# A four-part transformer pass on one core: token order, rows of zeros, and work put ahead of a branch

## The chip, the cores and the metric

The kernel runs on one core of one Trainium2 chip. TensorE (PE) multiplies, VectorE (DVE), ScalarE (ACT) and GpSimd (POOL) work on its results, and SyncE (SP) issues most of the transfers. The metric is the device time of one execution in microseconds. Three runs of the kernel before gave a median of 1152.88 us (1152.8 to 1152.9).

## The reference, cut to what matters

Four sequences of 1024 tokens, 128 features each, go through four layers, each followed by a layer norm:

```python
x = layernorm(x + softmax_causal(q k^T * scale - slopes * rel) v @ W_o.T)         # 16 heads of 8
x = layernorm(x + w3(gelu(h2(gelu(h1(silu(w1 x) * w2 x))))))                       # ternary weights, hidden 512
x = layernorm(x + (x + scan(1 - gate, gate * tanh(W_s val + b_s)) @ W_o.T + b_o))  # gated recurrence over a sequence
x = layernorm(x + shared(x) + expert[argmax(x @ Wg)](x))                           # geglu, 8 experts, hidden 512
```

Heads have 8 features, so a score is a short sum. The ternary weights are whole numbers times a scale; the kernel splits numbers into an upper and a lower part where one pass of TensorE would not be exact enough.

## The kernel before, in words

There are three stages, each a set of five programs, one for each engine, that wait for one another by semaphores.

**Project and attend (0 to about 517 us).** Queries and keys are split into parts, six products of parts are stacked as 48 rows (PART_ROWS) of an operand, and further rows carry what is added to a score: three rows of the position line on the key side against three rows of ones on the query side, and two rows by which the row maximum is subtracted later, on the query side, against two rows of ones on the key side. So `find_max` (L604) multiplies 51 rows (MAX_ROWS) and the scores proper (`qk`, L625) 53 (ROWS). Two heads lie in one operand, at partitions 0 and 64 (HALF), and each uses its own half of TensorE's rows. There are four operand buffers (AHEAD); `load_constants` (L289) fills the rows of ones once for each, `load` (L298) fills the rest for every piece of work by SP's queue, `store_shift` the two rows of the maximum.

**Token layers (517 to 985 us).** The rest of the attention layer, the whole second and third layer, and the shared part of the fourth run over eight groups of 512 tokens. One step is the list `TOKEN_STEP` (L825): triples of a stage, a part of it and a lag, so that one step works on a group (lag 0), the group before (lag -1), the one before that (lag -2) and the next (lag 1). All five engines run the same list in its order, each doing its own share of each entry. `Uses` numbers the uses of the four kinds of PSUM banks by that list (one bank each for "turn" and "tok", two each for "pair" and "hid") and runs two steps as a body; bodies -1 and 0, a loop over 1 and 2, bodies 3 and 4. So step t works on group t. The names in it: `attn` and `mix` transpose the attention's output and project it, `norm_mix`, `norm_down` and `norm_scan` are three layer norms in seven pieces each, `turn1`, `turn2`, `turn3` transpose what they give, `gate0`, `hid1`, `hid2`, `down` are the ternary layer, `scan_in`, `scan_mid`, `scan_out` the recurrence, `gate_s`, `down_s` the shared expert, `route` and `rank` the choice of experts. TensorE's program exists twice: with and without the lower parts of the ternary weights. DVE counts whether there are any (L1250 to L1254), TensorE sums the count over partitions (L1168), loads it to a register (L1170) and branches (L1171). With these inputs it takes the copy without lower parts.

**Experts (985 to 1149 us).** The tokens, sorted by expert, go through their expert's matrices in tiles.

In the traces, "x" is the normed group that turn1 and turn2 transpose, "group_slots" the one that turn3 transposes, "attn_t" the transposed attention, "state" the result of the scan, "hid_b" the halves of hid1's result that hid2 multiplies and "hid_whole" hid2's result.

Of the kernel before, what the change touches and what calls it, by code (L numbers as in the profile page):

```python
# [12 lines left out]
ALU = mybir.AluOpType  # L13
# [147 lines left out]
def constants():  # L161
# [4 lines left out]
    rows = np.ones((HEADS, ROWS - PART_ROWS, SEQ), np.float32)  # L166
    for n in range(3):
# [8 lines left out]
        "one_rows": bf16_bits(np.ones((3, 2, SEQ))),  # L176
# [79 lines left out]
class ScoreRows:  # L256
# [3 lines left out]
    def __init__(self, nc, ctx, n):  # L260
# [28 lines left out]
    def load_constants(self, sp, buffers):  # L289
# [3 lines left out]
        for u in buffers:  # L293
            for a in range(2):
                sp.dma_start(self.queries[u][self.of(a, PART_ROWS, MAX_ROWS), :, :],
                             self.n.ins["one_rows"]).then_inc(self.const_in[min(buffers)], 16)

    def load(self, sp, i, u):  # L298

        b, g = i // QUAD, i % QUAD  # L300
        for a in range(2):
# [11 lines left out]
            sp.dma_start(self.keys[u][self.of(a, PART_ROWS, ROWS), :, :],  # L313
# [124 lines left out]
def attend(nc, n, rows):  # L438
# [387 lines left out]
    ("norm_down", 0, -1), ("gate0", 0, 0), ("gate0", 1, 0), ("split0", 0, 0), ("norm_down", 1, -1), ("split0", 1, 0),  # L826
    ("gate0", 2, 0), ("gate0", 3, 0), ("gate_s", 0, -2), ("norm_down", 2, -1), ("split0", 2, 0), ("split0", 3, 0),
    ("gate_s", 1, -2), ("norm_down", 3, -1), ("attn", 0, 1), ("norm_down", 4, -1), ("gate_s", 2, -2),
    ("gate_s", 3, -2), ("hid1", 0, 0), ("rank", 0, -2), ("norm_down", 5, -1), ("norm_down", 6, -1),
    ("scatter", 0, -2), ("down_s", 0, -2), ("turn2", 0, -1), ("mix", 0, 1), ("norm_mix", 0, 1), ("norm_mix", 1, 1),  # L830
    ("norm_mix", 2, 1), ("hid1", 1, 0), ("scan_in", 0, -1), ("norm_mix", 3, 1), ("norm_mix", 4, 1),
    ("norm_mix", 5, 1), ("hid1", 2, 0), ("scan_mid", 0, -1), ("norm_mix", 6, 1), ("hid1", 3, 0), ("take", 0, 2),
    ("scan_out", 0, -1), ("hid2", 0, 0), ("norm_scan", 0, -1), ("norm_scan", 1, -1), ("norm_scan", 2, -1),
    ("turn1", 0, 1), ("norm_scan", 3, -1), ("norm_scan", 4, -1), ("norm_scan", 5, -1), ("norm_scan", 6, -1),
    ("hid2", 1, 0), ("hid2", 2, 0), ("turn3", 0, -1), ("hid2", 3, 0), ("route", 0, -1), ("down", 0, 0),
# [8 lines left out]
class Uses:  # L844
# [20 lines left out]
    def bodies(self, eng, task, absent, links=None):  # L865


        def body(b):
# [7 lines left out]
            for stage, m, r in self.tasks:  # L876
# [30 lines left out]
def token_layers(nc, n):  # L907
# [3 lines left out]
    with ExitStack() as ctx:  # L911
# [843 lines left out]
```

## Time and profile before

| | |
|---|---|
| median of three runs | 1152.88 us |
| the profiled execution | 1150.7 us, span of its trace 1148.9 us |
| granted TensorE clock, mean over the span | 0.909 of full |
| PE busy | 948.7 us (83% of the span) |
| DVE busy | 831.6 us (72%) |
| ACT busy | 557.9 us (49%) |
| POOL busy | 314.0 us (27%) |

The time of the execution is 1.8 us longer than the span, which runs from the first to the last instruction. A busy share is an average over three stages that differ: what bounds one is read in that stage. In the timeline each row has the start, the duration, the engine, the line, the operation with what it writes and reads, and in brackets how long the engine was idle before it and what it then waited for. "PEq" and "DVEq" stand for the sequencers of PE and DVE.

### The profile page before, as it was taken

What the parts mean: (1) busy time and instruction counts of PE and PEld (TensorE: products, weight loads), DVE (VectorE), ACT (ScalarE), POOL (GpSimd) and SP (SyncE); (2) the same over time, 40 slices, a digit from 0 to 9 for tenths busy, and PEclk for the clock granted to TensorE, in tenths of its full rate; (3) what the DMA queues carried; (4) which work ended last, traced back from release to release, by engine and by line L of the source; (5) the groups of instructions that cost most, each with busy time, mean ns of one, the idle gap of its engine ahead of it and who ended that gap; (6) DMA issues with size and microseconds to landing.
All of it is one profiled execution on the core that took longest, in us unless ns stands there. A gap on an engine that the chain in (4) does not pass through costs nothing. (4 is left out here: it accounts for less than half of the span.)

```text
span 1148.9 us, 23280 instructions
## 1 busy us (share of the span) xinstructions
PE 948.7 (83%) x6922; PEld 585.1 (51%) x6923; DVE 831.6 (72%) x2174; ACT 557.9 (49%) x861; POOL 314.0 (27%) x446
## 2 busy tenths in 40 slices
PE   6699999899989999882878787878788875389993
PEld 4333434344434433222657676767666664268882
DVE  5897999799969989693466868666686654366774
ACT  5206776666757777771544243434344331154441
POOL 5402222122222222240332313233141310223323
PEclk9658999999989999995989899989898996699997
DMA  4510111101110110145000000000000000412210
GB/s 160 192 72 4 36 38 37 40 24 36 36 34 26 35 32 3 29 126 202 10 10 1 29 1 29 1 28 17 11 19 1 19 15 5 166 34 66 68 46 28
DMA packets 30681, 50.69 MB, mean 44 GB/s; under 512 B 7448, under 2 KB 20248, under 8 KB 30192
## 3 DMA queue, kind: packets, MB, share of 16 engines
q1 hardware_dynamic: 27760, 42.51, 11.3%
q0 software_dynamic: 2816, 6.84, 1.7%
q8 instruction: 59, 0.97, 0.3%
q14 instruction: 46, 0.38, 0.1%
HBM read 33.84 MB, written 15.23 MB: 43 GB/s over the span
## 5 line engine op out<-in xcount | busy, mean ns | idle before, releaser
L708 ACT ACTIVATE probs<-ps_score 128x1024 f32<-128x1024 f32 (+3 forms) x384 | 290.6, 814 | 173.6 <-PE ps_score L625 172.3
L730 DVE TENSOR_REDUCE row_max<-ps_ring 128x1 f32<-128x512 f32 (+2 forms) x448 | 265.2, 645 | 36.5 <-PE ps_ring L604 24.7
L604 PE MATMUL ps_ring<-k_rows,q_rows 51*128 51x512 bf16 (+3 forms) x768 | 216.8, 355 | 21.1 <-DVE row_max L730 8.3
L583 POOL TENSOR_SCALAR_AFFINE_SELECT probs<-probs 128x256 f32<-128x256 f32 x256 | 105.2, 417 | 355.3 <-ACT probs L708 352.6
L642 PE MATMUL ps_out<-probs,v_quad 128*16 128x512 f32 (+3 forms) x1536 | 165.5, 504 | 1.2 <-POOL probs L583 0.6
L625 PE MATMUL ps_score<-q_rows,k_rows 53*128 53x512 bf16 (+3 forms) x768 | 151.0, 338 | 15.9 <-issue 7.7
L604 PEld LDWEIGHTS ps_ring<-k_rows,q_rows 51*128 51x128 bf16 x768 | 65.5, 95 | 188.1 <-DVE row_max L730 111.6
L1080 PE MATMUL ps_pair<-x_t,upper_parts 128*128 128x512 f32 x288 | 94.2, 423 | 21.6 <-DVE gated L1304 8.0
L730 DVE TENSOR_REDUCE row_max_late<-ps_ring 128x2 f32<-128x256 f32 (+2 forms) x192 | 103.8, 594 | 6.5 <-PE ps_ring L610 4.9
L610 PE MATMUL ps_ring<-mask 64*128 64x64 bf16 x1024 | 98.1, 197 | 0.0
L610 PEld LDWEIGHTS ps_ring<-mask 64*128 64x128 bf16 x1024 | 84.4, 101 | 24.5 <-issue 7.7
L1043 POOL TENSOR_TENSOR hid_a<-gated,hid_a 128x512 fp32r<-128x512 f32 x32 | 40.4, 1286 | 176.9 <-ACT hid_a L1193 176.9
L1080 PEld LDWEIGHTS ps_pair<-x_t,upper_parts 128*128 128x128 f32 x288 | 56.1, 199 | 42.2 <-DVE gated L1304 10.9
L1080 PE MATMUL ps_hid<-hid_b,upper_parts 128*128 128x512 f32 x256 | 74.4, 444 | 0.9 <-ACT hid_b L1216 0.7
L625 PEld LDWEIGHTS ps_score<-q_rows,k_rows 53*128 53x128 bf16 x768 | 50.4, 94 | 47.7 <-ACT probs L708 26.0
L1080 PE MATMUL ps_hid<-hid_a,upper_parts 128*128 128x512 f32 x256 | 70.5, 415 | 3.2 <-ACT hid_a L1193 1.7
L1221 ACT ACTIVATE hid_whole<-ps_hid,sb_sh 128x512 f32<-128x512 f32 x32 | 22.0, 688 | 85.3 <-PE ps_hid L1080 85.3
L1046 POOL TENSOR_TENSOR hid_b<-unsplit,hid_b 128x512 fp32r<-128x512 f32 x32 | 42.2, 1322 | 66.8 <-ACT hid_b L1216 66.7
L1080 PEld LDWEIGHTS ps_hid<-hid_b,upper_parts 128*128 128x128 f32 x256 | 53.8, 218 | 12.8 <-ACT hid_b L1216 1.1
L1487 POOL DMA_INDIRECT out<-expert_normal,expert_out_ids x40 | 38.3, 958 | 79.0 <-DVE expert_normal L244 69.9
L1080 PEld LDWEIGHTS ps_hid<-hid_a,upper_parts 128*128 128x128 f32 x256 | 47.9, 191 | 18.7 <-issue 3.4
L1033 POOL DMA_INDIRECT slots<-group_slots,slot_at x32 | 31.3, 979 | 89.6 <-DVEq L1369 64.0
(184 smaller groups left out, 1548.9 us busy)
## 6 DMA issues: line engine op xcount, KB each, us to landing
qk_parts<-probs SPq DMA_DIRECT2D x8, 768.0 KB, 5.7
expert_rows<-slots SPq DMA_DIRECT2D x40, 128.5 KB, 2.1
sb_e<-in_e SPq DMA_DIRECT2D x2, 2048.0 KB, 11.9
q_rows<-qk_parts SPq DMA_DIRECT2D x32, 96.0 KB
k_rows<-qk_parts SPq DMA_DIRECT2D x32, 96.0 KB
q_rows<-qk_parts SPq DMA_DIRECT2D x32, 64.0 KB
k_rows<-qk_parts SPq DMA_DIRECT2D x32, 64.0 KB
x_g<-in_x SPq DMA_DIRECT2D x8, 256.0 KB, 3.1
```

The source lines that it names most:

```text
L583: pool.affine_select(out=tile, in_=tile, compare_op=ALU.is_ge, fill=0.0, base=0, pattern=[[0, 2], [1, P]], channel_multiplier=-1).then_inc ...
L604: last = pe.matmul(out, q_rows[u][row(a, 0, MAX_ROWS), pair, qb * P:(qb + 1) * P], k_rows[u][row(a, 0, MAX_ROWS), pair, k0:k0 + nk], start ...
L610: last = pe.matmul(out[:, at:at + HALF], mask[row(a, 0, HALF), h, :], mask[row(a, 0, HALF), 2, 0:HALF], start=False, stop=h == 1)
L625: last = pe.matmul(ps_score[:, 2 * pair + a, span(s):GROUP], k_rows[u][row(a, 0, ROWS), pair, kb * P:(kb + 1) * P], q_rows[u][row(a, 0, RO ...
L642: last = pe.matmul(ps_out[32 * j:32 * j + VCOLS, span(s):GROUP], v_quad[u % 2][:, kb, j * VCOLS:(j + 1) * VCOLS], probs[:, s % (LAG + 1), ...
L708: act.activation(probs[:, s % (LAG + 1), 2 * pair:2 * pair + 2, span(s):GROUP], ps_score[:, 2 * pair:2 * pair + 2, span(s):GROUP], ACT.Exp ...
L730: dve.tensor_reduce(out, ps_ring[:, place[1], 0:len(heads) * nk].rearrange("p (m k) -> p m k", k=nk), axis=AX.X, op=ALU.max).then_inc(ring ...
L1033: pool.indirect_dma_start(n.slots[:, :], bass.IndirectOffsetOnAxis(slot_at[:, k:k + 1], 0), slots[:, k, :], None).then_inc(scattered, 16)
L1043: pool.tensor_tensor(hid_a[:, 1, m, :], gated[:, m % 2, :], hid_a[:, 0, m, :].bitcast(F32), ALU.subtract).then_inc(gated_split, 1)
L1046: pool.tensor_tensor(hid_b[:, 1, m, :], unsplit[:, m % 2, :], hid_b[:, 0, m, :].bitcast(F32), ALU.subtract).then_inc(hid_split, 1)
L1080: last = pe.matmul(out, (upper, lower)[weight][k][at], x[part], start=start and i == 0, stop=stop and i == len(parts) - 1)
L1487: pool.indirect_dma_start(n.out[:, :], bass.IndirectOffsetOnAxis(out_ids[:, k:k + 1], 0), normal[:, k, :], None).then_inc(scattered, 16)
```

## The change

There are three parts. First, both score operands are filled to 64 rows: `find_max` multiplies 62 and `qk` 64, the added rows being zeros. The zeros come from a table beside the ones, once for each buffer, by two more transfers per buffer; the three rows of the line that `load` brings for every piece of work are now without the two rows of ones that came with them.

Second, in the list of the token step `turn3` and `route` of a group stand a step later, behind the first and the fourth part of `gate0`, and three entries change places: `scan_mid` with the middle of `norm_mix`, `scan_out` with the first part of `hid2`, `turn1` with the second part of `hid2`.

Third, a method `Uses.opening` runs the first group's entries up to `mix` on PE and DVE ahead of the branch, and the bodies leave them out. The sum of the flags goes to another PSUM bank, and DVE's other preparations stand behind the copy of the transposed attention.

```diff
-MAX_ROWS = PART_ROWS + 3
-ROWS = MAX_ROWS + 2
+LINE_ROWS = 3
 HALF = 64
+ROWS = HALF
+MAX_ROWS = ROWS - 2
...
+    filler = np.ones((ROWS - PART_ROWS, 2, SEQ), np.float32)
+    filler[LINE_ROWS:MAX_ROWS - PART_ROWS] = 0.0
...
                 sp.dma_start(self.queries[u][self.of(a, PART_ROWS, MAX_ROWS), :, :],
-                             self.n.ins["one_rows"]).then_inc(self.const_in[min(buffers)], 16)
+                             self.n.ins["one_rows"][0:MAX_ROWS - PART_ROWS]).then_inc(self.const_in[min(buffers)], 16)
+                sp.dma_start(self.keys[u][self.of(a, PART_ROWS + LINE_ROWS, ROWS), :, :],
+                             self.n.ins["one_rows"][LINE_ROWS:ROWS - PART_ROWS]).then_inc(self.const_in[min(buffers)], 16)
...
-            sp.dma_start(self.keys[u][self.of(a, PART_ROWS, ROWS), :, :],
+            sp.dma_start(self.keys[u][self.of(a, PART_ROWS, PART_ROWS + LINE_ROWS), :, :],
...
-    ("norm_down", 0, -1), ("gate0", 0, 0), ("gate0", 1, 0), ("split0", 0, 0), ("norm_down", 1, -1), ("split0", 1, 0),
+    ("norm_down", 0, -1), ("gate0", 0, 0), ("turn3", 0, -2), ("gate0", 1, 0), ("split0", 0, 0), ("norm_down", 1, -1),
...
-    ("hid2", 1, 0), ("hid2", 2, 0), ("turn3", 0, -1), ("hid2", 3, 0), ("route", 0, -1), ("down", 0, 0),
+    ("hid2", 2, 0), ("hid2", 3, 0), ("down", 0, 0),
...
+    def opening(self, task, absent, end):
+
+        missed = {}
+        for stage, m, r in self.tasks:
+            if r == 2:
+                for kind, (at, count) in missed.items():
+                    absent(kind, at, count)
+                missed.clear()
+                task(-1, r, stage, m)
+                if stage == end:
+                    return
...
+            uses.opening(task, absent, "mix")
             pe.wait_ge(flagged, 1)
-            pe.matmul(ps_turn[:, 0:1], w["ones"][:, :], flag[:, 0:1], start=True, stop=True).then_inc(flags_summed, 1)
+            pe.matmul(ps_hid[:, 0, 0:1], w["ones"][:, :], flag[:, 0:1], start=True, stop=True).then_inc(flags_summed, 1)
...
-            link(dve.tensor_copy(n.ends[:, GROUP_TILES - 1, :], w["region_starts"][:, :]))
             link(dve.tensor_scalar(flags[:, :], n.lower_ends[:, :, :].rearrange("p s k -> p (s k)"), 0.0, None, ALU.not_equal))
             dve.tensor_reduce(flag[:, 0:1], flags[:, :], axis=AX.X, op=ALU.max).then_inc(flagged, 1)
-            dve.wait_ge(flags_summed, 1)
-            dve.tensor_copy(flag_count[:, :], ps_turn[:, 0:1]).then_inc(flagged, 1)
...
+            uses.opening(task, absent, "mix")
+            link(dve.tensor_copy(n.ends[:, GROUP_TILES - 1, :], w["region_starts"][:, :]))
...
+            dve.wait_ge(flags_summed, 1)
+            dve.tensor_copy(flag_count[:, :], ps_hid[:, 0, 0:1]).then_inc(flagged, 1)
+            uses.bodies(dve, task, absent, links, opened="mix")
```

**TensorE at the opening of the token layers.** Before, from the sum of the flags (reading sb_ones) to the first transposes of the normed group; sb_eye is the identity, sb_wo_t the attention's output matrix:

```order
L1168 MATMUL ps_turn<-flag,sb_ones 128x1
L1170 TENSOR_LOAD flag_count
L1170 ISA x2
L1171 COMPARE_AND_BRANCH
L1059 MATMUL ps_turn<-sb_eye,attn 128x128 x4
L1066 MATMUL ps_tok<-sb_wo_t,attn_t 128x128 x4
L1059 MATMUL ps_turn<-sb_eye,x 128x128 x4
```

The same place of the changed kernel:

```order
L1083 MATMUL ps_turn<-sb_eye,attn 128x128 x4
L1090 MATMUL ps_tok<-sb_wo_t,attn_t 128x128 x4
L1193 MATMUL ps_hid<-flag,sb_ones 128x1
L1195 TENSOR_LOAD flag_count
L1195 ISA x2
L1196 COMPARE_AND_BRANCH
L1083 MATMUL ps_turn<-sb_eye,x 128x128 x4
```

The transposes and the projection of the first group moved from behind the branch to the front of the flags' sum; the next work behind the branch is now turn1.

**TensorE around the scan's projection, in the loop's body.** Before, from the third and fourth part of hid1 (reading hid_a) to turn1; sb_ws_t is the matrix of scan_mid and the rows that read hid_b are hid2:

```order
L1080 MATMUL ps_hid<-hid_a,upper_parts 128x512 x8
L1143 REGISTER_ALU
L1144 MATMUL ps_pair<-val,sb_ws_t 128x512
L981 REGISTER_ALU
L1080 MATMUL ps_hid<-hid_a,upper_parts 128x512 x8
L981 REGISTER_ALU
L1066 MATMUL ps_tok<-sb_wo_t,state 128x128 x4
L981 REGISTER_ALU
L1080 MATMUL ps_hid<-hid_b,upper_parts 128x512 x3
L1136 REGISTER_ALU
L1080 MATMUL ps_hid<-hid_b,upper_parts 128x512 x5
L1115 REGISTER_ALU
```

The same place of the changed kernel, from the fourth part of hid1 on:

```order
L1104 MATMUL ps_hid<-hid_a,upper_parts 128x512 x8
L1005 REGISTER_ALU
L1104 MATMUL ps_hid<-hid_b,upper_parts 128x512 x3
L1160 REGISTER_ALU
L1104 MATMUL ps_hid<-hid_b,upper_parts 128x512 x5
L1005 REGISTER_ALU
L1090 MATMUL ps_tok<-sb_wo_t,state 128x128 x4
L1104 MATMUL ps_hid<-hid_b,upper_parts 128x512 x8
L1139 REGISTER_ALU
L1083 MATMUL ps_turn<-sb_eye,x 128x128 x4
```

The first part of hid2 moved ahead of the scan's projection (the matmul that reads state), and the second part ahead of turn1.

**TensorE from the end of a step into the next.** Before; sb_wg is the matrix of route, sb_w_t that of down, and the row that reads x_t and upper_parts into ps_pair is gate0 of the next step:

```order
L1059 MATMUL ps_turn<-sb_eye,group_slots 128x128 x4
L981 REGISTER_ALU
L1080 MATMUL ps_hid<-hid_b,upper_parts 128x512 x8
L981 REGISTER_ALU
L1066 MATMUL ps_turn<-sb_wg,x_t 128x8 x8
L981 REGISTER_ALU
L1138 REGISTER_ALU
L1066 MATMUL ps_tok<-sb_w_t,hid_whole 128x128 x16
L1080 MATMUL ps_pair<-x_t,upper_parts 128x512 x4
```

The changed kernel, from the last part of hid2:

```order
L1104 MATMUL ps_hid<-hid_b,upper_parts 128x512 x8
L1005 REGISTER_ALU
L1162 REGISTER_ALU
L1090 MATMUL ps_tok<-sb_w_t,hid_whole 128x128 x16
L1148 REGISTER_ALU
L1104 MATMUL ps_pair<-x_t,upper_parts 128x512 x4
L1083 MATMUL ps_turn<-sb_eye,group_slots 128x128 x4
L1005 REGISTER_ALU
L1104 MATMUL ps_pair<-x_t,upper_parts 128x512 x4
```

The transposes of group_slots left the gap between two parts of hid2 and stand behind the first part of gate0; the eight small matmuls of route, which stood in front of down, follow behind gate0's fourth part.

## Rows read from the trace of the kernel before

**Rows 1.** busy time by windows: length, then PE, PEld, DVE, ACT, POOL, clock, DMA, GB/s

```profile
100.00:200.00 100.00, 96.02 (x989) 38.88 (x986) 90.81 (x177) 71.47 (x100) 27.18 (x66) 1.00 0.10 32
674.00:726.00 52.00, 42.67 (x234) 35.20 (x233) 36.65 (x113) 20.66 (x33) 15.07 (x13) 0.97 0.05 16
```

**Rows 2.** waits of the whole run: us in total, times, longest us

```profile
PE ps_tok L1066 <- DVE state L1328: 32.5, 8, 5.3
...
PE ps_turn L1059 <- PEq L1165: 9.2, 3, 8.2
```

**Rows 3.** timeline, opening of the second stage: start us, us, [idle before <-releaser]

```profile
520.27 0.17 DVE L1252 TENSOR_REDUCE flag<-flags 128x1 f32<-128x12 f32 x1
...
529.34 1.08 PE L1059 MATMUL ps_turn<-sb_eye,attn 128*128 128x128 f32 x4 [8.20 <-PEq L1165]
...
531.37 2.07 PE L1066 MATMUL ps_tok<-sb_wo_t,attn_t 128*128 128x128 f32 x8 [0.95 <-DVEq L1369]
...
539.64 1.08 PE L1059 MATMUL ps_turn<-sb_eye,x 128*128 128x128 f32 x4 [6.20 <-DVE x L244]
```

**Rows 4.** timeline, second half of the steady step 674.24 to 725.76

```profile
701.41 2.41 PE L1080 MATMUL ps_hid<-hid_a,upper_parts 128*128 128x512 f32 x8
...
702.39 0.69 ACT L1228 ACTIVATE activ<-ps_pair,sb_b_s 128x512 f32<-128x512 f32 x1
...
705.28 1.26 POOL L1046 TENSOR_TENSOR hid_b<-unsplit,hid_b 128x512 fp32r<-128x512 f32 x1 [1.41 <-ACT hid_b L1216]
...
705.39 1.69 DVE L1324 TENSOR_TENSOR val<-activ 128x512 f32<-128x512 f32 x1
...
707.12 1.51 DVE L1328 TENSOR_TENSOR_SCAN state<-kept,val 128x512 f32<-128x512 f32 x1
...
708.78 1.62 PE L1066 MATMUL ps_tok<-sb_wo_t,state 128*128 128x128 f32 x6 [4.96 <-DVE state L1328]
...
712.96 0.60 PE L1059 MATMUL ps_turn<-sb_eye,x 128*128 128x128 f32 x4
...
718.16 0.63 PE L1059 MATMUL ps_turn<-sb_eye,group_slots 128*128 128x128 f32 x4 [0.93 <-DVE group_slots L244]
...
720.48 1.85 PE L1066 MATMUL ps_turn<-sb_wg,x_t 128*128 128x8 f32 x16
...
722.18 3.82 PE L1066 MATMUL ps_tok<-sb_w_t,hid_whole 128*128 128x128 f32 x32
```

**Rows 5.** timeline, start of the same step on PE

```profile
676.72 2.14 PE L1080 MATMUL ps_pair<-x_t,upper_parts 128*128 128x512 f32 x8 [0.41 <-DVE gated L1304]
...
679.80 0.50 PE L1080 MATMUL ps_pair<-x_t,upper_parts 128*128 128x512 f32 x1 [0.94 <-DVE gated L1304]
```

**Rows 6.** timeline, PE's scan projections in step 1 and step 7

```profile
604.94 1.22 PE L1066 MATMUL ps_tok<-sb_wo_t,state 128*128 128x128 f32 x8 [2.33 <-DVE state L1328]
...
912.38 1.44 PE L1066 MATMUL ps_tok<-sb_wo_t,state 128*128 128x128 f32 x8 [2.41 <-DVE state L1328]
```

**Rows 7.** busy time by windows, in the first stage

```profile
85.00:90.00 5.00, 5.00 (x31) 1.97 (x31) 4.83 (x9) 3.62 (x5) 2.39 (x6) 0.50 0.06 22
...
46.00:97.00 51.00, 47.81 (x277) 20.17 (x281) 45.61 (x86) 6.58 (x10) 3.20 (x8) 0.50 0.21 76
```

**Rows 8.** page, costliest groups: busy us, mean ns | idle before, first stage's matmuls and loads

```profile
L604 PE MATMUL ps_ring<-k_rows,q_rows 51*128 51x512 bf16 (+3 forms) x768 | 216.8, 355 | 21.1 <-DVE row_max L730 8.3
...
L625 PE MATMUL ps_score<-q_rows,k_rows 53*128 53x512 bf16 (+3 forms) x768 | 151.0, 338 | 15.9 <-issue 7.7
L604 PEld LDWEIGHTS ps_ring<-k_rows,q_rows 51*128 51x128 bf16 x768 | 65.5, 95 | 188.1 <-DVE row_max L730 111.6
...
L610 PEld LDWEIGHTS ps_ring<-mask 64*128 64x128 bf16 x1024 | 84.4, 101 | 24.5 <-issue 7.7
```

**Rows 9.** timeline, SyncE's queue ahead of the first stage's loop, and PE's first find_max there

```profile
45.27 4.72 SPq L295 DMA_DIRECT2D q_rows<-in_one_rows  x6
...
69.35 0.28 PE L604 MATMUL ps_ring<-k_rows,q_rows 51*128 51x128 bf16 x1
```

More of the change, by code:

```diff
@@ L165, in constants @@
     line = -(slopes[:, None] * np.arange(SEQ, dtype=np.float32)[None, :]).astype(np.float32)
-    rows = np.ones((HEADS, ROWS - PART_ROWS, SEQ), np.float32)
-    for n in range(3):
+    rows = np.ones((HEADS, LINE_ROWS, SEQ), np.float32)
+    for n in range(LINE_ROWS):
         rows[:, n] = (bf16_bits(line).astype(np.uint32) << 16).view(np.float32)
         line = line - rows[:, n]
+    filler = np.ones((ROWS - PART_ROWS, 2, SEQ), np.float32)
+    filler[LINE_ROWS:MAX_ROWS - PART_ROWS] = 0.0
     r = np.arange(P)
@@ L175, in constants @@
         "key_rows": bf16_bits(rows),
-        "one_rows": bf16_bits(np.ones((3, 2, SEQ))),
+        "one_rows": bf16_bits(filler),
         "mask": bf16_bits(half_masks()),
@@ L825 @@
 TOKEN_STEP = (
[L826 to L829 removed]
+    ("norm_down", 0, -1), ("gate0", 0, 0), ("turn3", 0, -2), ("gate0", 1, 0), ("split0", 0, 0), ("norm_down", 1, -1),
+    ("split0", 1, 0), ("gate0", 2, 0), ("gate0", 3, 0), ("route", 0, -2), ("gate_s", 0, -2), ("norm_down", 2, -1),
+    ("split0", 2, 0), ("split0", 3, 0), ("gate_s", 1, -2), ("norm_down", 3, -1), ("attn", 0, 1), ("norm_down", 4, -1),
+    ("gate_s", 2, -2), ("gate_s", 3, -2), ("hid1", 0, 0), ("rank", 0, -2), ("norm_down", 5, -1), ("norm_down", 6, -1),
     ("scatter", 0, -2), ("down_s", 0, -2), ("turn2", 0, -1), ("mix", 0, 1), ("norm_mix", 0, 1), ("norm_mix", 1, 1),
[L831 to L833 removed]
+    ("norm_mix", 2, 1), ("hid1", 1, 0), ("scan_in", 0, -1), ("hid1", 2, 0), ("scan_mid", 0, -1), ("norm_mix", 3, 1),
+    ("norm_mix", 4, 1), ("norm_mix", 5, 1), ("norm_mix", 6, 1), ("hid1", 3, 0), ("take", 0, 2), ("hid2", 0, 0),
+    ("scan_out", 0, -1), ("norm_scan", 0, -1), ("norm_scan", 1, -1), ("norm_scan", 2, -1), ("hid2", 1, 0),
     ("turn1", 0, 1), ("norm_scan", 3, -1), ("norm_scan", 4, -1), ("norm_scan", 5, -1), ("norm_scan", 6, -1),
[L835 removed]
+    ("hid2", 2, 0), ("hid2", 3, 0), ("down", 0, 0),
 )
@@ L863, in bank, with bodies @@
         return self.place[stage, m, r % 2][1] % BANKS[BANK_OF[stage]]
-    def bodies(self, eng, task, absent, links=None):
+    def opening(self, task, absent, end):
[8 more added lines that the diff above has]
+                    return
+            elif stage in BANK_OF:
+                kind = BANK_OF[stage]
+                at, count = missed.get(kind, (self.before(-1, r, stage, m), 0))
+                missed[kind] = at, count + 1
+    def bodies(self, eng, task, absent, links=None, opened=None):
         def body(b):
@@ L874, in give_up @@
                 missed.clear()
-            for stage, m, r in self.tasks:
+            tasks = self.tasks
+            if isinstance(b, int) and b == -1 and opened:
+                tasks = tasks[tasks.index((opened, 0, 2)) + 1:]
+            for stage, m, r in tasks:
                 if not isinstance(b, int) or 0 <= 2 * b + r < GROUPS:
@@ L1172, in _ @@
                 lower_parts = True
-                uses.bodies(pe, task, absent)
+                uses.bodies(pe, task, absent, opened="mix")
             with pe.Else():
                 lower_parts = False
-                uses.bodies(pe, task, absent)
+                uses.bodies(pe, task, absent, opened="mix")
         @block.scalar
```

9 lines of the change are left out of this document (4 added, 5 removed).

## The prediction

> **What bounds the kernel now.** I first read busy time by windows. In the steady attention (100 to 200 us) PE is busy 96.02 of 100 us and DVE 90.81, at the full clock: a change there must shorten PE's work. In a steady step of the token layers (674 to 726 us) no engine is near its limit: PE has 42.67 of 52 us and DVE 36.65 [rows 1]. So the step is bound by waits of PE, its busiest engine. The list of waits names the largest there: PE's projection of the scan's state waits 32.5 us in 8 places, up to 5.3 us; and one wait of 8.2 us belongs to PE's own sequencer [rows 2]. The timeline shows where: the 8.20 us lie behind the branch, between the flags' sum and the first transposes [rows 3]; the scan's wait recurs in every step, 4.96 us in the one that I follow [rows 4], 2.33 in step 1 and 2.41 in step 7 [rows 6]. Five steps (2 to 6) are steady, with the same pattern. The experts' stage isn't touched.
>
> **The opening.** Before, DVE's flags are reduced at 520.44, the flags' sum on PE ends 8.20 us ahead of 529.34, so at 521.14, then come the branch's 8.20 us, the attention's transposes (1.08), a wait of 0.95 for DVE's copy, the projection (2.07, until 533.44), and a wait of 6.20 for DVE's norm, up to turn1 at 539.64 [rows 3]. After, the transposes start at about 520.5, and the projection ends at 520.5 + 1.08 + 0.95 + 2.07 = 524.6. The flags' sum takes about 0.6 (521.14 less 520.5), until 525.2, and the branch as long as before: 533.4. DVE's norm now runs during the branch. It took 539.64 - 533.44 = 6.2, and from 524.6 on, with the flag's copy ahead of it, it is done by about 531.5. So the branch is late, not the norm, and turn1 starts at 533.4: **-6.2**. DVE's moved preparations stand between its copy and the flag's copy, and lie beside PE's projection. If the fetch behind the branch is shorter the norm is the limit, -8; if it grows as much as was hidden, 0.
>
> The Trainium skill ("Runtime: NRT & Kernel Launch", section "Instruction fetch mechanics") says that a taken branch out of the prefetched pages makes the engine wait for a fetch of the target. By that the wait doesn't vanish and is only given company, as in the sum above; the 8.20 us of this trace agree. Had the branch itself become free, the sum would be lower by the 1.9 us to 531.5.
>
> **A steady step, second half.** Before: hid1's last part ends at 703.82 (701.41 + 2.41). PE then waits for state until 708.78, and the projection, the first part of hid2 (4.18 us together; the step's mean clock of 0.97 [rows 1] leaves about 3 us at half clock, and I put them here, behind the wait) lead to turn1 at 712.96; then hid2's second and third part end at 717.23, so about 1.9 us each; 0.93 us of waiting for DVE, turn3 (0.63), hid2's last part, route (1.85), and down at 722.18 [rows 4].
>
> After, hid2's first part follows hid1's last at 703.82. Its last matmul needs POOL's split of hid_b, which ends at 705.28 + 1.26 = 706.54: it ends at about 706.8, with about 1 us of waiting left. Meanwhile ACT's tanh is done at 702.39 + 0.69 = 703.08, and DVE, without the norm's pieces in front, needs 1.69 + 1.51: state is ready at 706.3, instead of 708.63, before PE wants it. The projection takes about 1.2, as in step 1 [rows 6], until 708.0; hid2's second part until 709.9. turn1 needs the norm pieces, now behind the scan: 706.3, the 2.3 us of small instructions between 703.08 and 705.39, and 1.1 for the last piece, so about 709.8 to 710.4; I take 710.1. With 0.4 for turn1 and twice 1.9, hid2 ends at 714.3; down then waits for ACT's last part (0.69 and about 0.3 on the way) until 715.3, since route no longer covers it. 715.3 against 722.18 is -6.9; I take **-6.8**.
>
> **The next step's start.** turn3 and route (0.63 + 1.85 = 2.48) now stand among gate0's parts, where PE waits 0.41 and 0.94 us for DVE [rows 5]. If they fill these, 2.48 - 1.35 = **+1.1**. If DVE, which gets turn3's subtraction and route's six small instructions there, delays gate0 as much again, +2.5; below nothing it can't fall. Net of a steady step: -5.7.
>
> **All steps.** Steps 2 to 6: 5 x -5.7 = -28.5. Step 1 had a wait of 2.33 instead of 4.96, so -6.8 + 2.6 = -4.2, and no turn3 of an earlier group at its start. Step 7 had 2.41: -6.8 + 2.6 + 1.1 = -3.1. The step after gets turn3 and route in front of its gate_s: +2.5. Step 0 has no scan: 0. Together **-33.3**.
>
> **The rows of zeros.** No matmul gets more columns or comes twice. The page gives 355 ns for find_max with 51 rows and 338 for qk with 53: more rows, not more time. The loads of weights are 95 ns with 51 rows and 101 ns for another line with 64 [rows 8]. If the 6 ns were the rows' and all 2 x 768 loads were on the path, this would cost 9.8 us; a load mostly lies beside a matmul. The other bound is the clock: between 46 and 97 us it is 0.50, though PE is busy 47.81 of 51 us, all 5.00 from 85 to 90 [rows 7], and at 100 it is 1.00. If fuller columns of the array changed that, DVE, busy 45.61 of these 51 us, would still leave at most 5.4 us. I know no row in which rows alone change the clock or a duration, so I take **0**, with -5.4 and +9.8 as ends. SyncE's issues ahead of the loop double from six in 4.72 us to twelve: 4.7 us later in that queue, and the first find_max is at 69.35, 19 us after the issues' end at 49.99 [rows 9]. I take these as hidden; they would cost 4.7 if the queue were full until then. Each later load brings two rows of ones less.
>
> The Trainium skill ("TensorE: Matmul & The Clock Gate", section "Step-by-step: what each phase is for") says that loading weights takes time by columns and that rows don't matter. The 6 ns between the two lines are small against that, but not nothing. By that rule the zeros cost 0, by the rows at most those 9.8 us.
>
> **Sum.** -6.2 - 33.3 = -39.5 against the profiled execution's 1150.7: 1111.2. The median of the runs shown lies 2.2 us above that execution, so 1113.4; I say **1113**. By its own terms (each step by 1 us, opening -8 to 0) the likeliest case lies between 1106 and 1121.
>
> **Rivals.** *The zeros raise the clock.* For it: the low clock with a busy PE in rows 7. Against it: DVE is nearly as busy there. With 5.4 us at the start and as much at most in later low stretches, about 8 less: 1105. *The wait moves to DVE.* The scan now goes ahead of the norm, whose end turn1 needs, the scan's own norm starts behind that, and route's instructions stand between gate0's products; POOL's splits run beside them, and one small instruction already stretched there. For it: hid2's first part still waits for POOL, which waits for ACT [rows 4]. Against it: DVE has 15 us free in a step [rows 1]. Half of the steps' gain, 16.7, is lost: 1130. *The opening pays nothing*, since the fetch behind the branch grows as the work ahead of it, or the projection waits for weights: 1119.6. *Slower: the 62 and 64 rows make matmuls longer.* One mechanism, at L604 and L625, on PE, which bounds the attention. If their 216.8 and 151.0 us [rows 8] grew as the rows (62/51 and 64/53), that is 47 + 31 = 78 us, of which PE's free 4% (some 17 us of 417) takes a part: +61, 1174. It decides from 39.5 us / 1536 matmuls = 26 ns each. Against it: the 355 and 338 ns above.
>
> **How the numbers follow.** My forecast 0.53, the clock in attention 0.16, the wait on DVE 0.18, no gain at the opening 0.05: all faster, 0.92. The slower rival 0.06. Losses that just cancel the gain 0.02: within 0.2% (2.3 us, about what a measurement of this kernel can tell from no change). The range reaches to the two larger rivals on either side, from 1101 to 1133; what it leaves out is the slower rival and the outer half of these two.
>
> **What would show it.** In the profile after: turn1 of the first group about 6 us earlier, with a wait for PE's sequencer in front of it and none for DVE; the wait for state at the scan's projection gone or under 1 us, with the clock full through hid2; a steady step 5.7 us shorter; hid2's first part waiting about 1 us for POOL's split, and down about 1 us for ACT; gate0's waits gone, turn3 and route in their place. The attention's end moves by less than 5 us and find_max's mean by less than 10 ns. A wait for DVE above 2 us at turn1 or gate0, or an attention that is over 10 us shorter or longer, would make the forecast wrong.

## The result, and the profile after

The changed kernel takes 1099.32 us (median of 4 runs, 1096.99 to 1101.73) against 1152.84 for the kernel before (4 runs): the ratio is 0.9537, with a 95% interval of 0.9513 to 0.9562. The forecast was 1113, with a range of 1101 to 1133. The direction and the likeliest mechanism held; the gain is 53.5 us instead of 39.9, and the time lies 1.7 us below the range. Two further sets of runs gave 1098.56 (0.9536, 0.9518 to 0.9555) and 1097.77 us (0.9552, 0.9526 to 0.9577).

The profiled execution took 1096.99 us with a span of 1095.2; that of before 1150.7 and 1148.9. The two traces divide the 53.7 us between the spans as follows. A place is the start of the named work on PE, if nothing else is said.

| stretch | before | after | difference | forecast |
|---|---|---|---|---|
| first stage, to DVE's first instruction of the second | 518.23 | 511.46 | -6.8 | 0 |
| opening, from there to gate0 | 24.00 | 18.03 | -6.0 | -6.2 |
| step 0, to down | 30.93 | 28.15 | -2.8 | 0 |
| step 1, down to down | 45.30 | 41.24 | -4.1 | -4.2 |
| steps 2 to 6 | 259.96 | 226.31 | -33.7 | -28.5 |
| step 7 | 46.26 | 43.71 | -2.6 | -3.1 |
| to the experts' first matmul | 69.23 | 70.72 | +1.5 | +2.5 |
| experts | 154.99 | 155.58 | +0.6 | 0 |

**Opening.** The timeline after, from the attention's transposes to those of the normed group, answers [rows 3]:

```profile
513.79 1.11 PE L1083 MATMUL ps_turn<-sb_eye,attn 128*128 128x128 f32 x4 [3.28 <-DVEq L1387]
...
523.03 1.11 DVE L247 TENSOR_SCALAR x<-summed_x,moments,rs 128x128 f32<-128x128 f32 x4
...
526.90 1.08 PE L1083 MATMUL ps_turn<-sb_eye,x 128*128 128x128 f32 x4 [8.74 <-PEq L1189]
```

DVE's norm of the first group is done at 523.03 + 1.11 = 524.14, and PE's next work behind the branch starts at 526.90: the wait for its sequencer (8.74 us, 8.20 before) is still there, and now the norm runs beside it.

**A steady step.** Windows of two steps after, with PE, PEld, DVE, ACT, POOL and the clock; they answer the second of [rows 1]:

```profile
603.00:648.00 45.00, 40.75 (x228) 33.03 (x227) 36.20 (x113) 20.54 (x33) 15.17 (x13) 1.00 0.06 19
...
648.00:693.00 45.00, 40.86 (x227) 33.02 (x227) 36.21 (x113) 20.53 (x33) 14.86 (x13) 1.00 0.06 19
```

PE is busy for 40.8 of 45 us, at a clock of 1.00; before it was 42.67 of 52, at 0.97. PE's rows of the second of these windows and the start of the next step answer [rows 4, 5]:

```profile
676.02 2.39 PE L1104 MATMUL ps_hid<-hid_a,upper_parts 128*128 128x512 f32 x8
...
679.84 0.50 PE L1104 MATMUL ps_hid<-hid_b,upper_parts 128*128 128x512 f32 x1 [0.76 <-ACT hid_b L1241]
...
681.41 0.50 PE L1104 MATMUL ps_hid<-hid_b,upper_parts 128*128 128x512 f32 x1 [0.38 <-POOL hid_b L1070]
...
681.75 1.05 PE L1090 MATMUL ps_tok<-sb_wo_t,state 128*128 128x128 f32 x8
...
684.51 0.66 PE L1083 MATMUL ps_turn<-sb_eye,x 128*128 128x128 f32 x4
...
689.61 0.60 PE L1090 MATMUL ps_tok<-sb_w_t,hid_whole 128*128 128x128 f32 x3 [0.78 <-ACT hid_whole L1246]
...
694.20 0.60 PE L1083 MATMUL ps_turn<-sb_eye,group_slots 128*128 128x128 f32 x4
...
698.07 1.85 PE L1090 MATMUL ps_turn<-sb_wg,x_t 128*128 128x8 f32 x16
```

hid2's first part waits 0.76 us for ACT and 0.38 for POOL's split. The projection of the state at 681.75 waits for nothing, and lasts 1.05 us for its eight records instead of 2.05 (of which [rows 4] show six). turn1 follows hid2's second part at once, down waits 0.78 us for ACT, and turn3 and route stand at 694.20 and 698.07, among gate0. From hid1's last part to down it is 689.61 - 676.02 = 13.59 us; before, 722.18 - 701.41 = 20.77 [rows 4].

**The products with more rows.** The page's groups after answer [rows 8]:

```profile
L609 PE MATMUL ps_ring<-k_rows,q_rows 62*128 62x512 bf16 (+3 forms) x768 | 215.3, 353 | 21.6 <-DVE row_max L735 8.4
...
L609 PEld LDWEIGHTS ps_ring<-k_rows,q_rows 62*128 62x128 bf16 x768 | 65.3, 95 | 186.3 <-DVE row_max L735 110.0
...
L630 PE MATMUL ps_score<-q_rows,k_rows 64*128 64x512 bf16 (+3 forms) x768 | 149.5, 335 | 15.3 <-issue 7.2
```

353 ns (355 before), 95 ns (95) and 335 ns (338): here the added rows made neither the matmuls nor the loads longer.

### The profile page after: what moved, and what is told of

Same layout as the page of the kernel before. It is cut to its first block and busy times, and to the rows that moved or that the text cites. A ratio compares the mean times of both kernels' runs of the same rounds, so it can differ in the third digit from the quotient of the medians.

```text
span 1095.2 us, 23286 instructions
## 1 busy us (share of the span) xinstructions
PE 930.1 (85%) x6922; PEld 571.8 (52%) x6923; DVE 828.2 (76%) x2174; ACT 557.0 (51%) x861; POOL 315.3 (29%) x446
## 5 line engine op out<-in xcount | busy, mean ns | idle before, releaser
L609 PE MATMUL ps_ring<-k_rows,q_rows 62*128 62x512 bf16 (+3 forms) x768 | 215.3, 353 | 21.6 <-DVE row_max L735 8.4
L647 PE MATMUL ps_out<-probs,v_quad 128*16 128x512 f32 (+3 forms) x1536 | 162.4, 495 | 1.2 <-ACT out_rows L702 0.7
L609 PEld LDWEIGHTS ps_ring<-k_rows,q_rows 62*128 62x128 bf16 x768 | 65.3, 95 | 186.3 <-DVE row_max L735 110.0
L630 PE MATMUL ps_score<-q_rows,k_rows 64*128 64x512 bf16 (+3 forms) x768 | 149.5, 335 | 15.3 <-issue 7.2
L1104 PE MATMUL ps_hid<-hid_b,upper_parts 128*128 128x512 f32 x256 | 67.8, 403 | 9.2 <-ACT hid_b L1241 5.7
L630 PEld LDWEIGHTS ps_score<-q_rows,k_rows 64*128 64x128 bf16 x768 | 50.4, 94 | 45.9 <-ACT probs L713 25.4
L1104 PEld LDWEIGHTS ps_hid<-hid_b,upper_parts 128*128 128x128 f32 x256 | 46.3, 188 | 24.5 <-ACT hid_b L1241 9.1
L1604 ACT ACTIVATE expert_hid_t<-expert_ps_h 128x512 f32<-128x512 f32 x40 | 23.9, 598 | 63.7 <-PE expert_ps_h L1546 63.7
```

Source lines behind the costliest of these rows:

```text
L609: last = pe.matmul(out, q_rows[u][row(a, 0, MAX_ROWS), pair, qb * P:(qb + 1) * P], k_rows[u][row(a, 0, MAX_ROWS), pair, k0:k0 + nk], start ...
L630: last = pe.matmul(ps_score[:, 2 * pair + a, span(s):GROUP], k_rows[u][row(a, 0, ROWS), pair, kb * P:(kb + 1) * P], q_rows[u][row(a, 0, RO ...
L647: last = pe.matmul(ps_out[32 * j:32 * j + VCOLS, span(s):GROUP], v_quad[u % 2][:, kb, j * VCOLS:(j + 1) * VCOLS], probs[:, s % (LAG + 1), ...
L1104: last = pe.matmul(out, (upper, lower)[weight][k][at], x[part], start=start and i == 0, stop=stop and i == len(parts) - 1)
```

## The experiments

Every kernel was timed beside the kernel before, and each ratio is against that. Single runs of one changed kernel lie 1 to 7 us apart, those of before up to 12 (1146 to 1159 us in one set); a ratio's interval is some 0.1 to 0.3% to either side.

**Each part alone.** First only the zeros, whose lines are cut here to the numbers of rows:

```diff
+LINE_ROWS = 3
+ROWS = HALF
+MAX_ROWS = ROWS - 2
```

> The rows of zeros alone, on the kernel before. Theory A (the 62 and 64 rows bring the clock to 1.00 earlier in the attention and shorten its later low stretches): about 1146 us, 7 us less than before; the clock is 1.00 from about 90 us on instead of 98, less than 14 us of low clock between 200 and 500 us, the second stage starts at about 511.5. Theory B (the rows do nothing, the 6.8 us of the profiled execution are the chance of one execution): a median within 2 us of before, single runs on both sides, and a second stage that starts near 518.2 on average. Slower by up to 9.8 us if a weight load costs by rows.

1147.58 us, ratio 0.9981 (0.9969 to 0.9993): a small gain, nearer to 2 us than to 7.

Then the other two parts together, with 51 and 53 rows:

```diff
-ROWS = HALF
-MAX_ROWS = ROWS - 2
+MAX_ROWS = PART_ROWS + 3
+ROWS = MAX_ROWS + 2
```

> The changed kernel with 51 and 53 rows, without the zeros: token order and opening alone. Theory A: about 1106 us, 7 more than the changed kernel, the second stage starts at 518.2. Theory B: 1099 to 1101, with the changed kernel's spread of 4.7 us over its runs. By my forecast's other terms, as measured in the profile after (-6.0 opening, -2.8, -4.1, -33.7, -2.6, +1.5 for the steps), -46 to -47 us against before.

1103.12 us, 0.9585 (0.9566 to 0.9603). Nearly all of the gain needs no zeros.

The token order alone (the table `TOKEN_STEP` of the changed kernel in the kernel before):

> The other token order alone, on the kernel before. By the forecast's terms -33.3 us (1119.6); by the profile after -41.6 (1111), the 2.8 of step 0 included, if those come from the order; 1114 if they come from the opening. Steady steps of 45.4 us instead of a mean of 52.0, no wait for state above 1 us, the clock 1.00 in steps 2 to 6. Attention unchanged, second stage from 518.2.

1110.09 us, 0.9649 (0.9623 to 0.9675), 40.3 us less than before. Its steady steps take 45.3 us on average (52.0 before), the projection of the state waits for nothing in steps 1 to 7, and the clock is 1.00 throughout steps 2 to 6.

The opening alone (`uses.opening(task, absent, "mix")` ahead of the branch, the list as before):

> The opening alone, on the kernel before. Forecast -6.2 us (1146.7), turn1 of the first group 15.4 us after the stage's first instruction instead of 21.4; a wait of about 8.7 us for PE's sequencer in front of it. If step 0's 2.8 us in the profile after (its low clock at 565 to 568 us gone) come from an earlier start, -9. The rival, that the branch's wait grows by what stands ahead of it: 0.

1143.73 us, 0.9945 (0.9927 to 0.9963): -6.3 us by the ratio (4.3 to 8.4 by its interval), with turn1 at 16.48 us after the stage's first instruction instead of 21.41, which is -4.9 in this one profile; its wait for the sequencer was 9.78 us there. So the opening's term holds within that. Step 0 took 30.06 us, as long as in other kernels with the old order (29.6 to 30.9); with the new order 28.0 to 29.8, on average 1.5 us less. So its gain goes with the order.

**The two halves of the order.** First, only the moves around the scan (that of scan_mid is left out of the lines here):

```diff
-    ("scan_out", 0, -1), ("hid2", 0, 0), ("norm_scan", 0, -1), ("norm_scan", 1, -1), ("norm_scan", 2, -1),
+    ("hid2", 0, 0), ("scan_out", 0, -1), ("norm_scan", 0, -1), ("norm_scan", 1, -1), ("norm_scan", 2, -1), ("hid2", 1, 0),
...
-    ("hid2", 1, 0), ("hid2", 2, 0), ("turn3", 0, -1), ("hid2", 3, 0), ("route", 0, -1), ("down", 0, 0),
+    ("hid2", 2, 0), ("turn3", 0, -1), ("hid2", 3, 0), ("route", 0, -1), ("down", 0, 0),
```

> Of the token order only the moves around the scan (scan_mid, scan_out, turn1), on the kernel before; turn3 and route stay at the step's end. The wait for state goes, but turn3 needs the scan's norm, which starts no earlier by as much, so I expect a wait of about 3 us at turn3: down comes about 2.5 us earlier than before, a steady step is 48.5 to 49.5 us instead of 52.0 and the time about 1132 to 1136. If the two halves of the order don't depend on each other, -6.7 less what turns_only gives.

1166.29 us, 1.0135 (1.0103 to 1.0166): **slower than before, by 1.35% or some 15 us**. My expectation had the wait, but not its size nor what follows it. The timeline of one of its steady steps:

```profile
712.14 1.13 PE L1066 MATMUL ps_tok<-sb_wo_t,state 128*128 128x128 f32 x8
...
721.01 1.11 DVE L244 TENSOR_SCALAR group_slots<-summed_x,moments,rs 128x128 f32<-128x128 f32 x4
...
722.27 0.91 PE L1059 MATMUL ps_turn<-sb_eye,group_slots 128*128 128x128 f32 x4 [4.85 <-DVE group_slots L244]
...
722.83 3.50 PE L1080 MATMUL ps_hid<-hid_b,upper_parts 128*128 128x512 f32 x8
```

The projection of the state waits for nothing. But DVE reaches the scan's norm only after the mix's norm, and turn3, which stands between two parts of hid2, now waits 4.85 us for it: as long as the scan's projection did before. The part of hid2 behind that wait takes 3.50 us for its eight matmuls, against 2.10 for the same part in the kernel before, and the step 54.5. Windows from down to down, of this step and of the one followed before (length, PE, PEld, DVE, ACT, POOL, clock):

```profile
673.39:727.87 54.48, 45.03 (x229) 36.82 (x230) 36.31 (x113) 20.00 (x32) 14.86 (x13) 0.93 0.05 16
```

```profile
670.66:722.18 51.52, 42.19 (x230) 34.72 (x230) 36.65 (x113) 20.67 (x34) 15.07 (x13) 0.97 0.05 16
```

PE is idle for 9.45 us in the one and 9.33 in the other: the waits only changed places. The step is longer by PE's busy time, at a clock of 0.93 instead of 0.97. The clock's part in that is not shown, since other steps of the kernel before have 0.93 and 42 to 44 us of busy time.

Then, only turn3 and route at the next step's start (their new places are left out here):

```diff
-    ("hid2", 1, 0), ("hid2", 2, 0), ("turn3", 0, -1), ("hid2", 3, 0), ("route", 0, -1), ("down", 0, 0),
+    ("hid2", 1, 0), ("hid2", 2, 0), ("hid2", 3, 0), ("down", 0, 0),
```

> Of the token order only turn3 and route at the next step's start, on the kernel before. The wait for state (about 5 us) and the low clock behind it stay. At the step's end 0.93 + 0.63 + 1.85 us go, about 0.8 for ACT at down come, and 1.0 at the next start: -1.6 per steady step, about 50.4, and 1142 in all. If the halves are independent, the two single gains add up to the 40.3 us of the whole order; by my theory they give some 25, and the rest belongs to the pair.

1143.45 us, 0.9929 (0.9904 to 0.9954); a steady step takes 51.1 us. The wait for state and the one for ACT are both in its rows:

```profile
705.42 2.04 PE L1066 MATMUL ps_tok<-sb_wo_t,state 128*128 128x128 f32 x8 [4.96 <-DVE state L1328]
...
717.36 2.83 PE L1066 MATMUL ps_tok<-sb_w_t,hid_whole 128*128 128x128 f32 x23 [0.78 <-ACT hid_whole L1221]
```

So one half loses 15 us, the other gains 8, and both together gain 40: the scan's moves need turn3 out of the way.

**What the branch's wait is.** First the experts' 4 MB of tables behind the token loop's loads:

```diff
...
             load(GROUPS // 2 - 1, 1)
+            for k, table in n.expert_w.items():
+                sp.dma_start(table[:, :, :], n.ins[k]).then_inc(n.experts_in, 16)
```

> The changed kernel with the experts' 4 MB of tables issued behind the token loop's loads, some 270 us later, instead of just ahead of the branch. My theory on the branch's 8.74 us (a fetch of instructions that queues behind those transfers, 11.9 us long and issued 5 us before it): the wait falls below 3 us, turn1 follows DVE's norm at 524.2 less the same offset, about 12.7 us after the stage's first instruction instead of 15.4, and the time falls by 2.7 us. Rival (a fixed cost of the jump): 8.7 us and no gain.

1100.17 us, 0.9542 (0.9522 to 0.9561): no gain, and my theory fell. The wait behind the branch without those transfers:

```profile
529.79 1.09 PE L1082 MATMUL ps_turn<-sb_eye,x 128*128 128x128 f32 x4 [8.16 <-PEq L1188]
```

8.16 us, against 7.96, 8.24 and 8.74 in three profiles of the changed kernel. Then the two copies exchanged, so that the used one stands straight behind the branch:

```diff
-            with pe.If(count > 0):
-                lower_parts = True
+            with pe.If(count < 1):
+                lower_parts = False
```

> The changed kernel with the two copies of TensorE's program exchanged: the copy without lower parts, which these inputs use, stands right behind the branch, so that no jump is taken. If the 8.2 to 8.7 us are the price of the jump, PE's sequencer is back within 2 us, turn1 waits for DVE's norm instead, about 13 us after the stage's first instruction instead of 14.7 to 15.4, and the time falls by 2 to 2.7 us to about 1096. If they are the price of reading the count into a register, nothing changes. The jump over the other copy at the token layers' end lies beside the 16 us in which the experts' first tile waits for its transfer; if it doesn't, the tail of 70.7 us grows by up to 8.

1097.28 us, 0.9537 (0.9518 to 0.9557). The opening's rows:

```profile
512.33 1.80 DVE L1275 TENSOR_SCALAR flags<-lower_ends 128x12 f32<-128x12 f32 x1 [0.33 <-PEq L447]
...
523.89 1.11 DVE L247 TENSOR_SCALAR x<-summed_x,moments,rs 128x128 f32<-128x128 f32 x4
...
525.15 1.08 PE L1083 MATMUL ps_turn<-sb_eye,x 128*128 128x128 f32 x4 [6.13 <-DVE x L247]
```

PE now waits for DVE's norm, 6.13 us, and turn1 stands 12.82 us after DVE's first instruction instead of 14.6 to 15.4. The branch has a row of its own on PE's sequencer (times it ran: shortest, median and longest ns, first and last start); the changed kernel, then this one:

```profile
L1196 PEldq COMPARE_BRANCH  x1: 6649/6649/6649, 519.3 to 519.3; - x1
```

```profile
L1196 PEldq COMPARE_BRANCH  x2: 88/2085/4082, 520.1 to 921.8; - x2
```

The jump to the other copy took 6.65 us, going straight on 0.09. So most of the price is the jump's. Of the 8.74 us before turn1 the other 2.1 are the count's way through DVE into the register ahead of the branch (1.1) and what the sequencer does behind it (1.0). Over the 15 profiles in which the jump is taken it lasted 5.5 to 7.4 us; without the 4 MB beside it 5.47, so those are at most a small part of it. The jump over the other copy now comes at the token layers' end, where it takes 4.08 us; from the last down to the end of the span it is 226.1 us, 226.3 in the changed kernel, so it costs nothing to be seen there. The time can't be told from the changed kernel's.

GpSimd's zeroing, moreover, behind the flags:

```diff
+            pool.wait_ge(flagged, 1)
             pool.memset(padding, 0.0).then_inc(zeroed, 1)
```

> As the run before, and GpSimd's zeroing of the padding (1.81 us) waits for the flags, so that it no longer runs beside DVE's first instruction, which took 1.80 us there and 0.17 otherwise. The attention's transposes start 1.6 us earlier after the stage's first instruction (about 0.8 instead of 2.3), and all that hangs on them too: 1094.5. If the zeroing then delays DVE's copy of the transposed attention or its preparations as much, no gain.

1096.13 us, 0.9523 (0.9504 to 0.9542). DVE's first instruction takes 0.17 us instead of 1.80, with the zeroing behind it:

```profile
513.36 0.17 DVE L1276 TENSOR_SCALAR flags<-lower_ends 128x12 f32<-128x12 f32 x1 [0.33 <-PEq L447]
...
513.79 1.81 POOL L1073 MEMSET hid_whole<- 128x2056 f32 x1 [3.30 <-DVE flag L1277]
```

turn1 stands at 11.26 us. Both steps work in the trace, some 3.4 to 4.2 us together from the stage's first instruction to turn1; the time is the lowest median so far, but the intervals overlap, so that the gain in time is not shown.

**What the zeros do.** The changed kernel again, and two variants of the kernel before that take the zeros apart, one with the zeros in the score product alone, one with the transfers alone:

> The changed kernel itself, again, beside the three others of this set on one chip. If the attention's 6.8 us in its first profile were half chance (the clock's first rise at 90 us, against 92 to 98 in the five other kernels profiled, whatever their rows), its rise is now later than 90 us in the profile and its second stage starts at 513 to 516; the median is then 1099 to 1101. If the rows cause all of it, 511.5 again.

1098.56 us, as said above; the first rise of the clock at 91 us, the second stage from 512.86.

```diff
-                    last = pe.matmul(out, q_rows[u][row(a, 0, MAX_ROWS), pair, qb * P:(qb + 1) * P],
+                    last = pe.matmul(out, q_rows[u][row(a, 0, PART_ROWS + LINE_ROWS), pair, qb * P:(qb + 1) * P],
```

> Zeros in the score product alone: qk multiplies 64 rows, find_max still 51; otherwise the kernel before. Theory A1 (rows in either product keep the clock up in the steady attention, where both run): the low clock between 110 us and the stage's end falls from 17 us to 10 to 14 and the time by 1 to 2 us. Theory A2 (what counts is find_max, which runs alone when the low stretches begin): 17 us and no change. Theory B (nothing in the rows): no change in either and none in the run with zeros in both.

1149.83 us, 0.9975 (0.9957 to 0.9994), with 17.1 us of low clock (clock at half) between 110 us and the stage's end.

```diff
+                sp.dma_start(self.keys[u][self.of(a, ROWS, HALF), :, :],
+                             self.n.ins["one_rows"][0:HALF - ROWS]).then_inc(self.const_in[min(buffers)], 16)
```

> The kernel before with the six and twelve constant transfers of the changed one, into rows that no product reads, and with 51 and 53 rows multiplied. If the zeros' gain (2.8 us, 17 us of low clock to 10) came from the shifted start and not from the rows, it is seen here too; by the rows' theory the low clock stays at 17 us and the time within 1 us of before.

1150.56 us, 0.9992 (0.9978 to 1.0007), 17.1 us of low clock: the transfers cost and bring nothing that can be told from the noise.

Then side by side on one chip:

> The changed kernel, as the measure for the two beside it on the same chip: 1097 to 1100, low clock between 110 us and the end of the first stage 10.2 to 10.3 us as in the six profiles of kernels with zeros in both products.

> The changed kernel without the zeros (51 and 53 rows). If the zeros are worth what the low clock says, 7 us at half clock that fall away, it is 3 to 4 us slower than the changed kernel in the same set, with 17 us or more of low clock. If the 2 to 5 us seen so far, against other runs of before, are the spread of single runs, less than 1.5 us.

> The changed kernel with find_max cut back to 51 rows; the score product keeps its 64. If find_max's rows carry the effect alone, as the run with zeros in the score product only suggests, this equals the changed kernel without zeros: 17 us of low clock and 3 to 4 us slower than the changed kernel. If both products count, 10 to 17 us and 1 to 3.

1097.77 us (0.9552, 0.9526 to 0.9577), 1100.31 (0.9572, 0.9546 to 0.9599) and 1099.02 (0.9561, 0.9538 to 0.9585). The order is the expected one, 2.5 us from end to end instead of 3 to 4, and the intervals overlap. The low clock is 13.6, 10.2 and 17.1 us: the second against the expectation. Windows show where it lies; before, after, and the two profiles of the kernel without zeros, in this order (the clock is the third number from the end):

```profile
215.00:235.00 20.00, 15.17 (x153) 5.85 (x150) 14.13 (x27) 9.05 (x15) 5.66 (x14) 0.91 0.14 45
325.00:345.00 20.00, 15.80 (x132) 5.49 (x125) 12.28 (x23) 8.01 (x14) 6.04 (x15) 0.74 0.13 44
```

```profile
215.00:235.00 20.00, 16.02 (x165) 6.89 (x160) 14.41 (x28) 10.69 (x16) 4.60 (x11) 0.83 0.14 44
325.00:345.00 20.00, 16.23 (x181) 7.87 (x181) 15.59 (x32) 11.28 (x17) 4.60 (x11) 0.91 0.14 44
```

```profile
215.00:235.00 20.00, 16.17 (x171) 6.72 (x171) 15.14 (x30) 9.95 (x17) 5.39 (x13) 0.91 0.14 45
325.00:345.00 20.00, 15.83 (x119) 5.40 (x120) 11.87 (x21) 7.09 (x13) 5.43 (x13) 0.66 0.14 44
```

```profile
215.00:235.00 20.00, 15.93 (x175) 6.70 (x171) 15.37 (x29) 10.01 (x16) 5.67 (x14) 0.91 0.14 45
325.00:345.00 20.00, 15.91 (x171) 6.71 (x170) 15.19 (x29) 10.01 (x16) 5.39 (x13) 0.91 0.14 45
```

The clock falls to half near 220 and 330 us in every kernel, for 3 to 14 us. Over all profiles, by windows of 1 us between 110 us and the stage's end, the low clock is 10.2 to 13.7 us with zeros in both products (8 profiles, mean 11.1) and 10.2 to 24.0 without zeros in find_max (10 profiles, mean 17.8; one of them at 10.2). By an estimate, 6.7 us at half clock are 3.3 us of time where PE is the limit, and the three comparisons of times gave 2.2, 2.5 and, between sets, about 5. The profiles have a third measure: DVE's first instruction of the second stage stands at 511.5 to 514.9 us in the eight with zeros in both products (mean 513.0) and at 514.8 to 519.0 in the ten others (517.0). So the zeros gain some 2 to 5 us, 4 by the profiles. That the clock is how they do it fits these means but is not shown: one kernel without zeros has as little low clock as those with them. Whether find_max alone carries it stays open: qk_zeros gained as much time as both, but its one profile has 17.1 us of low clock and its second stage at 517.0.

**One step further.** The next group's attention transposes in front of down, beside the straight branch and the late zeroing:

```diff
-("gate_s", 1, -2), ("norm_down", 3, -1), ("attn", 0, 1), ("norm_down", 4, -1),
+("gate_s", 1, -2), ("norm_down", 3, -1), ("norm_down", 4, -1),
...
+    ("hid2", 2, 0), ("hid2", 3, 0), ("attn", 0, 2), ("down", 0, 0),
```

> A version beyond the change: the straight branch and the late zeroing, and the next group's attention transposes moved from between gate_s's parts to the front of down, where PE waits 0.78 us for ACT's last part of hid2. PE's 0.6 us then fill that wait, and DVE's copy (0.69 us) leaves the stretch where gate_s waits 1.15 us for it: 0.6 us less in each of six steps, a steady step of 44.8 and 1093 in all. If gate_s's wait grows by as much as is taken from in front of it, no gain over 1096.

1096.24 us, 0.9533 (0.9507 to 0.9559); steady steps of 44.9 to 46.0 us (44.9 to 45.4 in the changed kernel). No gain: down's wait of 0.78 us for ACT is gone, and gate_s's wait for DVE is 1.60 us instead of 1.15, so the wait filled in one place came back in part in another.

## Why the prediction was right, and where it was wrong

In the traces the gain was 14 us larger than the sum's 39.5, and three terms of that sum make up the difference: the steady steps, "5 x -5.7 = -28.5", measured -33.7; the rows of zeros, taken as 0, with which the first stage ended 6.8 us earlier; and step 0, taken as 0, measured -2.8. The mechanism of the steps and of the opening held; these sizes failed. The steps' term went by one step, whose own gain came out too small in the sum and which had the least to gain of the five; the other two terms were put at nothing.

**The opening** was right: -6.2 forecast, -6.0 in the trace, -6.3 alone (-4.9 in that kernel's profile). The work moved ahead of the branch, the wait stayed, and DVE's norm fits beside it. The Trainium skill ("Runtime: NRT & Kernel Launch", section "Instruction fetch mechanics") says that a taken branch to a page that isn't prefetched waits for its fetch. The pair of runs agrees: the branch takes 6.65 us where the jump is taken and 0.09 where the used copy stands straight behind it.

**The steady step** was right in its order and too small in size. The chain that I worked out (hid2's first part waits about 1 us for POOL's split, measured 0.76 for ACT and then 0.38 for the split; the state no longer waited for; turn1 unhindered; down about 1 us for ACT, 0.78; +1.1 at the next start, where gate0 to gate_s went from 5.56 to 6.58, +1.0) stands in the rows. The step that I followed gained 6.2 us from down to down (51.52 to 45.35) instead of 5.7, since its second half gained 7.2 instead of 6.8 and the next start lost 1.0 instead of 1.1. That is half of the error in the term "5 x -5.7". The other half is that I took this step as the measure for five, and it was the one with the least low clock; the other four gained 6.3 to 7.5. Their windows before:

```profile
622.00:674.00 52.00, 42.25 (x229) 34.70 (x228) 36.81 (x113) 20.73 (x33) 14.79 (x13) 0.93 0.05 16
...
726.00:779.00 53.00, 43.67 (x231) 35.83 (x230) 36.52 (x114) 20.84 (x33) 15.09 (x13) 0.94 0.05 15
...
779.00:831.00 52.00, 42.63 (x229) 35.05 (x228) 36.59 (x113) 20.67 (x33) 15.08 (x13) 0.93 0.05 15
...
831.00:882.00 51.00, 42.53 (x230) 34.96 (x228) 36.43 (x113) 20.58 (x33) 14.07 (x12) 0.93 0.03 11
```

0.93 or 0.94, against 0.97 [rows 1] in the one that I followed: the clock stood at half for some 7 us instead of 3, in and behind the same wait. After, with that wait gone, it is 1.00 in all five. From the first to the last down row, before and then after:

```profile
618.46 1.81 PE L1066 MATMUL ps_tok<-sb_w_t,hid_whole 128*128 128x128 f32 x14
...
878.42 1.81 PE L1066 MATMUL ps_tok<-sb_w_t,hid_whole 128*128 128x128 f32 x14
```

```profile
598.88 1.35 PE L1090 MATMUL ps_tok<-sb_w_t,hid_whole 128*128 128x128 f32 x10 [0.87 <-ACT hid_whole L1246]
...
825.19 3.81 PE L1090 MATMUL ps_tok<-sb_w_t,hid_whole 128*128 128x128 f32 x32 [0.87 <-ACT hid_whole L1246]
```

878.42 - 618.46 = 259.96 against 825.19 - 598.88 = 226.31: 52.0 us a step against 45.3, -6.7 instead of -5.7.

**Step 0** I put at 0, since it has no scan. It gained 1.5 us on average over the kernels' profiles, 2.8 in this one: turn1's wait of 0.73 us for DVE's norm went, and with it the low clock behind it, where hid2's 24 matmuls had taken 7.17 us. This looks like the same mechanism, and I had not looked there.

**Steps 1 and 7 and what follows** were right to 1 us (-4.1, -2.6, +1.5 against -4.2, -3.1, +2.5).

**The rows of zeros** I put at 0, since no duration depends on rows. That reason held (353, 95 and 335 ns, and the rule of the Trainium skill, "TensorE: Matmul & The Clock Gate", section "Step-by-step: what each phase is for", that a load's time goes by columns agrees with 95 ns for 51 and 62 rows). But it was no reason for no gain: the zeros gained 2 to 5 us. The rival on the clock was right in sign, not in its 8 us, and its cause is not shown. My sign that the attention's end would move by less than 5 us failed. The first stage's 6.8 us in this profile are more than that: the clock first stood at 1.00 from 90 us instead of 98. That moment lies between 88 and 97 us in the kernels with zeros in both products (mean 92.0) and between 91 and 98 in the others (95.3), so most of what goes beyond the 4 us above is the one execution's. Two of my readings were off without harm. The bound of 9.8 us for the loads is 9.2 from 6 ns and 1536 loads. And find_max runs from 46.06 us already, on a buffer filled earlier; 69.35 is its first row of the next piece of work. That the added transfers are hidden held all the same.

**The sum.** Added to the forecast's 39.5, the steps' 5.2, step 0's 1.5 and 2.5 to 4 for the zeros make 48.7 to 50.2; the single ratios multiply to 0.9578, 48.7 us as well. The whole measured 0.9536 to 0.9552, 51.6 to 53.5. The missing 1 to 5 us are about what the intervals of these ratios leave open together, and no run assigns them. Without the zeros, order and opening multiply to 0.9596, and together they measured 0.9585 and 0.9572.

**The other rivals.** DVE as the new bound did not come with the whole change, but the run with the scan's moves alone shows a wait for DVE's norm of 4.85 us at turn3, in a kernel that is some 15 us slower. That my forecast did not name turn3's move as the condition of the gain is a gap in it, though the sum had both. Longer matmuls by rows are excluded (353 and 335 ns).

## What to carry to other kernels

A wait that is moved out of an in-order engine's way uncovers the next one of the same chain. Move both ends, or measure each half: here one half alone made the kernel 15 us slower, and both together 40 us faster. What a wait costs includes the slower clock behind it, and that differs from one turn of a loop to the next; take the mean over the turns, by windows, not the turn that is easiest to read. Put the copy that the data will use straight behind a branch, or give the wait something to run beside.

## What the runs showed of the hardware that I had not expected

A taken jump to TensorE's other copy of the program took 5.5 to 7.4 us on PE's sequencer, 5.47 when 4 MB less were being loaded beside it; straight on, the branch took 0.09 us and PE waited only for the data. In and behind a wait of about 5 us on PE the clock stood at half for 3 to 7 us, in five steps out of five. An instruction of DVE of 0.17 us took 1.80 beside GpSimd's zeroing of 1.81 us. It took 0.17 again with the zeroing behind it. And the time of the kernel before, which three runs put within 0.1 us, spreads over 12 us in 23 runs of a later set.
